# A sorting network on one core: the copy of the low payloads made by ScalarE instead of VectorE

## The edit

From level 8 on (once the first pass has begun) and except in the steps right behind a pass, `compare` no longer copies the low payloads into `held`. ScalarE does it: `keep` waits for VectorE's count to reach the end of the step before (`held_at`), copies, and raises `held_ok`; VectorE's first predicated copy waits for `held_ok`. The mask's instruction now carries the count `kept`. ScalarE's program walks through the same levels in the same order, with the copies back from PSUM of a pass (`passed`) where a pass stands. `low_bit` and `top_bit` move out of VectorE's block so that both can use them, and ScalarE's block stands behind VectorE's in the file, since it reads the list `held_at` that VectorE's block makes.

```diff
-                def compare(pairs, rest, halves):
+                def compare(pairs, rest, halves, away):
...
                     at.need(max(kdone[h] for h in halves))
                     for lo, hi, m, t in spots:
-                        nc.vector.tensor_tensor(m, lo(a), hi(a), ALU.is_gt)
+                        last = nc.vector.tensor_tensor(m, lo(a), hi(a), ALU.is_gt)
                     at.need(max(vdone[h] for h in halves))
-                    for lo, hi, m, t in spots:
-                        last = nc.vector.tensor_copy(t, lo(pay))
+                    if away:
+                        held_at.append(max(vdone[h] for h in halves))
+                    else:
+                        for lo, hi, m, t in spots:
+                            last = nc.vector.tensor_copy(t, lo(pay))
                     kept = at.mark(last)
                     for lo, hi, m, t in spots:
                         nc.vector.tensor_tensor(lo(b), lo(a), hi(a), ALU.min)
                     for r in rest:
                         nc.vector.tensor_copy(r(b), r(a))
                     at.need(kept)
+                    if away:
+                        dve.wait_ge(held_ok, len(held_at))
                     for lo, hi, m, t in spots:
                         last = nc.vector.copy_predicated(lo(pay), m, hi(pay))
...
-                    compare(pairs, rest, (0, 1))
+                    compare(pairs, rest, (0, 1), state["pass"] > 0)
...
-                        compare(make(b0, b1), (), (h,))
+                        compare(make(b0, b1), (), (h,), state["pass"] > 0 and not first)
...
+                def keep(pairs):
+
+                    act.wait_ge(dve_n, held_at[done["steps"]])
+                    for lo, hi, n, o, y in pairs:
+                        last = nc.scalar.copy(aside(o, n, y), lo(pay))
+                    last.then_inc(held_ok, 1)
+                    done["steps"] += 1
+
+                def keep_low(n, to_pass):
+                    for bit in range(n - 2, -1, -1):
+                        if to_pass and bit == 0:
+                            for b0, b1 in HALF:
+                                keep([low_bit(bit, b0, b1)])
+                        else:
+                            keep([low_bit(bit, 0, TOP)])
+
+                for level in range(8, 19):
+                    if level >= 15:
+                        for bit in range(level - 15, 0, -1):
+                            keep(top_bit(bit)[0])
+                        for b0, b1 in HALF:
+                            keep(top_bit(0, b0, b1)[0])
+                    passed()
+                    keep_low(min(level, 14) - 7, True)
+                    passed()
+                    keep_low(7, level < 14 or level == 18)
+                passed()
```

More of the change, by code:

```diff
@@ L132, in gnn_kernel @@
                 "marked", "ends_ok", "typ_ok", "ends_out", "ends_in", "chain_ok", "first_in", "metaw"))
-            k_rdy, v_rdy, k_tr, v_tr, k_ev, v_ev = (sem(n) for n in ("k_rdy", "v_rdy", "k_tr", "v_tr", "k_ev", "v_ev"))
+            k_rdy, v_rdy, k_tr, v_tr, k_ev, v_ev, held_ok = (sem(n) for n in ("k_rdy", "v_rdy", "k_tr", "v_tr", "k_ev", "v_ev", "held_ok"))
+            held_at = []
             HALF = [(0, 8), (8, TOP)]
@@ L145, in gnn_kernel, with low_bit, side, top_bit @@
             PASS_BUF.append(turns % 2)
+            def low_bit(bit, b0, b1):
+                y = 1 << bit
+                def side(k):
+                    return lambda a: a[:, b0:b1, :].rearrange("p b (x two y) -> p (b x) two y", two=2, y=y)[:, :, k, :]
+                return (side(0), side(1), (b1 - b0) * L // 2, b0 * L // 2, y)
+            def top_bit(bit, b0=0, b1=TOP):
+                if bit == 0:
+                    def side(k):
+                        return lambda a: a[:, b0:b1, :].rearrange("p (g two) c -> p g two c", two=2)[:, :, k, :]
+                    return [(side(0), side(1), (b1 - b0) * L // 2, b0 * L // 2, L)], []
+                if bit == 1:
+                    def side(k):
+                        return lambda a: a[:, 0:12, :].rearrange("p (g two h) c -> p g two (h c)", two=2, h=2)[:, :, k, :]
+                    return [(side(0), side(1), 6 * L, 0, 2 * L)], [lambda a: a[:, 12:14, :]]
+                if bit == 2:
+                    return [(lambda a: a[:, 0:4, :], lambda a: a[:, 4:8, :], 4 * L, 0, L),
+                            (lambda a: a[:, 8:10, :], lambda a: a[:, 12:14, :], 2 * L, 4 * L, L)], [lambda a: a[:, 10:12, :]]
+                return [(lambda a: a[:, 0:6, :], lambda a: a[:, 8:14, :], 6 * L, 0, L)], [lambda a: a[:, 6:8, :]]
+            def aside(o, n, y):
+                return held[:, o:o + n].rearrange("p (x y) -> p x y", y=y)
             block = s0.enter_context(nc.Block())
@@ L242, in _ @@
                         last.then_inc(v_tr, 1)
[L244 to L274, removed]
             @block.vector
@@ L321, in compare @@
                         m = swap[:, state["buf"], o:o + n].rearrange("p (x y) -> p x y", y=y)
-                        t = held[:, o:o + n].rearrange("p (x y) -> p x y", y=y)
-                        spots.append((lo, hi, m, t))
+                        spots.append((lo, hi, m, aside(o, n, y)))
                     at.need(max(kdone[h] for h in halves))
                     for lo, hi, m, t in spots:
-                        nc.vector.tensor_tensor(m, lo(a), hi(a), ALU.is_gt)
+                        last = nc.vector.tensor_tensor(m, lo(a), hi(a), ALU.is_gt)
                     at.need(max(vdone[h] for h in halves))
-                    for lo, hi, m, t in spots:
-                        last = nc.vector.tensor_copy(t, lo(pay))
+                    if away:
[3 more added lines that the diff above has]
+                            last = nc.vector.tensor_copy(t, lo(pay))
                     kept = at.mark(last)
@@ L347, in compare @@
                         kdone[h], vdone[h] = k, v
[L349 to L368, removed]
                 def turn(views, halves):
@@ L485, in _, with parts, passed @@
                 dve_at["n"] = at.n
+            @block.scalar
+            def _(act):
+                act.wait_ge(w_tr, 1)
+                nc.scalar.copy(wT[:, 0:3, :].rearrange("p k c -> p (k c)"), psE[0:D, 0:3 * D])
+                nc.scalar.copy(wT[:, 3, :], psE[0:D, 2 * D:3 * D]).then_inc(w_ev, 1)
+                act.wait_ge(w_tr, 2)
+                nc.scalar.copy(wqp[:, 0, :], psP[0:D, 0:T])
+                nc.scalar.copy(wqp[:, 1, :], psP[0:D, 0:T]).then_inc(w_ev, 1)
+                def parts(n, hi, lo, w):
+                    act.wait_ge(pt_mm, 3 * n + 1)
+                    nc.scalar.copy(hi, psP[:, 0:w]).then_inc(pt_hi, 1)
+                    act.wait_ge(pt_mm, 3 * n + 2)
+                    nc.scalar.copy(mid0[:, 0:w], psP[0:T, 0:w])
+                    nc.scalar.copy(hi[T:2 * T], psP[T:2 * T, 0:w]).then_inc(pt_mid, 1)
+                    act.wait_ge(pt_mm, 3 * n + 3)
+                    nc.scalar.copy(lo, psP[0:T, 0:w]).then_inc(pt_out, 1)
+                act.wait_ge(prepb, 1)
+                parts(0, v2[:, 0:D], v2lo[0:T, 0:D], D)
+                for q in range(QB):
+                    n = min(4, NB - 4 * q)
+                    act.wait_ge(pt_tr, q + 1)
+                    nc.scalar.copy(eT[:, 0:n * L], psE[:, 0:n * L]).then_inc(pt_ev, 1)
+                    parts(q + 1, PT[:, 4 * q * L:(4 * q + n) * L], PTlo[0:T, 4 * q * L:(4 * q + n) * L], n * L)
+                done = {"passes": 0, "steps": 0}
+                def passed():
+                    n = done["passes"]
+                    end = n == PASSES - 1
+                    for h, (b0, b1) in enumerate(HALF):
+                        act.wait_ge(k_tr, 2 * n + h + 1)
+                        nc.scalar.copy(keys[PASS_BUF[n] ^ end][:, b0:b1, :], psK[h][:, 0:b1 - b0, :]).then_inc(k_ev, 1)
+                        act.wait_ge(v_tr, 2 * n + h + 1)
+                        nc.scalar.copy((payO if end else pay)[:, b0:b1, :], psV[h][:, 0:b1 - b0, :]).then_inc(v_ev, 1)
+                    done["passes"] += 1
+                def keep(pairs):
[22 more added lines that the diff above has]
+                passed()
+                assert done["steps"] == len(held_at)
```

## What the kernel has to compute

```python
def _hop(emb, head, tail, rel_e, W, N):
    a_input = jnp.concatenate([emb[head], emb[tail]], axis=-1)
    e = jnp.sum(a_input @ W * rel_e, axis=-1)
    e = jax.nn.leaky_relu(e, NEG_SLOPE)
    seg_max = jax.ops.segment_max(e, head, num_segments=N)
    ex = jnp.exp(e - seg_max[head])
    denom = jax.ops.segment_sum(ex, head, num_segments=N)
    alpha = ex / denom[head]
    agg = jax.ops.segment_sum(emb[tail] * alpha[:, None], head, num_segments=N)
    return agg + emb
...
for _ in range(N_HOPS):
    emb = _hop(emb, head, tail, rel_e, W, N)
    norm = jnp.maximum(jnp.linalg.norm(emb, axis=-1, keepdims=True), 1e-12)
    emb = emb / norm
    res = 0.5 * res + emb
```

## The kernel as it stood

| | |
|---|---|
| median of three runs | 5809.42 us (5805.15 to 5809.52) |
| the profiled execution | 5806.54 us, span on the core 5804.8 us |
| VectorE busy | 4227.0 us, 73% of the span, 14510 instructions |
| TensorE busy | 3025.6 us, 52% |
| GpSimd busy | 3349.3 us, 58% |
| ScalarE busy | 1184.5 us, 20%, 4455 instructions |
| VectorE by fortieths of the span (tenths busy) | 8899998677677776777767436777777677776777 |

### One profiled run, no edit

One profiled execution on the slowest core, in us unless ns is written; L12 is line 12 of the kernel. 1 busy time (PEld: TensorE's weight loads), 2 busy tenths in 40 slices (PEclk: granted clock), 3 DMA queues, 4 the chain that ended last, 5 costly groups with the idle time before them and its releaser, 6 DMA issues. The chain is left out here.

```text
span 5804.8 us, 102013 instructions
## 1 busy us (share of the span) xinstructions
PE 3025.6 (52%) x23525; PEld 2371.0 (41%) x23525; DVE 4227.0 (73%) x14510; ACT 1184.5 (20%) x4455; POOL 3349.3 (58%) x3535
## 2 busy tenths in 40 slices
PE   4411100566666665555666555656656656666661
PEld 1111100445544454444455324544545444454451
DVE  8899998677677776767767436777777677776777
ACT  3310000112222122121221331221212212122122
POOL 0000000777777777777777117777777777777770
PEclk9755555677677777777767557777777777777775
DMA  2000001222222222222222212222222222222223
GB/s 62 0 0 0 0 0 38 58 54 53 57 53 53 53 54 56 54 53 54 56 54 53 38 32 54 53 57 54 53 57 54 53 53 53 57 53 53 54 48 67
DMA packets 234922, 269.99 MB, mean 47 GB/s; under 512 B 140893, under 2 KB 149309, under 8 KB 234550
## 3 DMA queue, kind: packets, MB, share of 16 engines
q0 software_dynamic: 112640, 115.57, 10.2%
q1 hardware_dynamic: 121910, 151.13, 8.6%
HBM read 253.57 MB, written 12.88 MB: 46 GB/s over the span
## 5 line engine op out<-in xcount | busy, mean ns | idle before, releaser
L625 POOL DMA_INDIRECT G<-rows,ixs x3520 | 3343.3, 950 | 2301.7 <-DVE ixs L793 1229.6
L791 DVE SCALAR_TENSOR_TENSOR acc<-acc,aS,psY 65x128 f32 x3520 | 1206.7, 343 | 814.0 <-PE psY L689 553.8
L640 PE MATMUL psX<-PT,oht 128*128 x3532 | 945.7, 268 | 1240.1 <-DVE logit L752 1095.1
L689 PE MATMUL psY<-G,wr 128*65 128x128 f32 x7040 | 1305.4, 318 | 166.4 <-DVE acc L791 143.6
L752 DVE CUSTOM_DVE_ANT_0 junk<-psX,G 128x192 f32<-128x192 f32 x3520 | 1158.0, 346 | 276.0 <-DMA G<-rows,ixs 229.5
L640 PEld LDWEIGHTS psX<-PT,oht 128*128 128x128 bf16 x3532 | 411.5, 116 | 1523.0 <-issue 1507.6
L689 PEld LDWEIGHTS psY<-G,wr 128*65 128x65 f32 x7040 | 910.3, 165 | 257.7 <-issue 221.0
L643 PE MATMUL psX<-v2lo,oht 128*128 128x128 bf16 x3532 | 955.0, 270 | 0.0
L642 PE MATMUL psX<-v,oht 128*128 128x128 bf16 x3532 | 953.5, 270 | 0.0
L641 PE MATMUL psX<-PTlo,oht 128*128 x3532 | 933.8, 264 | 0.0
L716 ACT ACTIVATE wr<-G,wS 128x64 f32<-128x64 f32 x3520 | 863.0, 334 | 0.0
(11 more groups left out here) (165 smaller groups left out, 2186.8 us busy)
## 6 DMA issues: line engine op xcount, KB each, us to landing
tb<-types_lin SPq DMA_DIRECT2D x222, 512.0 KB
G<-rows,ixs POOLq DMA_INDIRECT x3520, 2.4
emb<-rows SPq DMA_DIRECT2D x14, 448.0 KB, 6.9
mt<-marks_d SPq DMA_DIRECT2D x110, 48.1 KB
rows<-xin SPq DMA_DIRECT2D x1, 3136.0 KB, 16.2
rows<-emb SPq DMA_DIRECT2D x14, 224.0 KB, 2.4
res<-rows SPq DMA_DIRECT2D x7, 448.0 KB, 6.9
out_dram<-res SPq DMA_DIRECT2D x13, 224.0 KB
```

The lines of the kernel that those rows point to most:

```text
L625: nc.gpsimd.indirect_dma_start(G[:, p, u, L:L + D], None, tab[hop], bass.IndirectOffsetOnAxis(ap=ixs[:, p, u:u + 1], axis=0)).then_inc(gat ...
L640: nc.tensor.matmul(x[:, 0:L], piece, PT[:, bass.ds(first, L)], start=True, stop=False)
L689: nc.tensor.matmul(psY[:, v % 8, :], wr[:, v // 16, v % 16, :], G[:, pq, v, 0:L], start=True, stop=True).then_inc(y_ok, 1)
L791: nc.vector.scalar_tensor_tensor(spot, spot, aS[:, pq, v:v + 1], psY[:, v % 8, :], ALU.mult, ALU.add).then_inc(acc_ok, 1)
```

## Measured

Faster: a run takes 0.92% less time than it did.

| | before | changed |
|---|---|---|
| median | 5808.11 us (4 runs, 5805.15 to 5809.52) | 5752.95 us (4 runs, 5749.83 to 5755.34) |
| ratio | | 0.9908, 95% interval 0.9896 to 0.9921 |
| profiled execution, its span | 5806.54, 5804.8 us | 5755.34, 5753.6 us |
| end of the ordering network | 973.70 + 1.02 = 974.72 us | 921.80 + 1.02 = 922.82 us |
| from there to the end of the span | 4830.1 us | 4830.8 us |

The changed kernel is faster by 55 us, 0.9%. The network lost 51.9 us, and what stands behind it is as long as it was. I forecast 5748 us in a range of 5739 to 5770, with 60 us from the network. Of those, 8 did not come.

What follows compares the result with a forecast made beforehand. VectorE's instruction list bounds the ordering network; gains of 44.1 + 2.1 + 5.6 + 3.5 + 4.6 = 59.9, say 60 us, off 5806.5 give 5746.5; set between that and 2.9 higher, at 5748 us, range 5739 to 5770.

Steps and rivals of the forecast that it cites:

- What bounds the kernel: Ordering network: as long as VectorE's instruction list, so removed instructions shorten execution one for one; time after it unchanged.
- the wait in the 90 whole steps with runs of 2 or more: VectorE before the first predicated copy: waits about 0.045 us for ScalarE, so each step gains 0.49, 44.1 us.
- 70 steps, runs of 4 or more: Whole network steps with runs of 4 or more: each gains 0.49 us, the copy's 0.535 less a 0.045 wait.
- 20 steps, runs of 2: Whole network steps with runs of 2: same 0.49 us gain each, ScalarE's copy taken as 0.94 us.
- the rest: Steps with runs of 1, first and second halves before passes, and top bits: 2.1, 5.6, 3.5 and 4.6 us.
- The rival of a dear hand-off: Each wait for `held_ok` costs 0.26 us, not 0.03; 90 steps give back 20.7 us: 5769 us; chance 0.12.
- The rival of short runs: ScalarE's copy with runs of 2 takes 1.69 us; 20 steps give back 15 us: 5764 us; chance 0.10.
- The rival of ScalarE and VectorE slowing each other: Shared SBUF reads stretch ScalarE's copy: no measurable gain, about 5805 us (0.04), or slower, 5837 or so (0.03).
- the steps with runs of 1: 4 whole steps with longer mask and minimum: ScalarE's chain hides, 4 x 0.53 = 2.1 us gained.
- the first halves: 17 first halves (512) of the last step before a pass: chain hidden, 17 x 0.33 = 5.6 us gained.
- the second halves: 17 second halves (384) before a pass: 0.15 us gained in 10 passes, 0.28 in 7, together 3.5 us.
- the top bits: Their 768 copies, two 512 + 256 steps and first halves gain 4.6 us together; second halves gain nothing.

Runs made afterwards that it cites:

- the run with neighbouring floats: Changed kernel, but in whole steps with runs of 2 or 1 ScalarE copies 896 neighbouring payload floats, payloads wrong; 5759.11 us, one run.

## Review

### Why the prediction was right, and where it was off

**What bounds the kernel** was right: the network is VectorE's list, the span became shorter by what the network lost (51.2 and 51.9 us), and the stretch behind it stayed (4830.1 and 4830.8 us). The median fell by 55.2 us, 3.3 more than the network lost. That lies within the scatter of the part behind the network (last section), so some 3 us of the forecast's nearness to the median, 5748 against 5752.95, are luck.

**The step that was mis-sized** is the wait in the 90 whole steps with runs of 2 or more. It was 0.11 us with runs of 4 or more (3.72 us a step against 3.61 where half the copy left nothing to wait for). I had put it at 0.045 us, with a hand-off of 0.03 and a copy of 0.94, and wrote that the cover is almost used up, so that anything longer is paid in full. It was paid in full. The gains here are sums over all steps, from start to start:

| term | forecast | measured |
|---|---|---|
| 70 steps, runs of 4 or more | 70 x 0.49 = 34.3 | 290.7 - 261.9 = 28.8 |
| 20 steps, runs of 2 | 20 x 0.49 = 9.8 | 120.7 - 114.3 = 6.4 |
| the rest | 15.8 | 51.9 - 35.2 = 16.7 |
| network | 60 | 51.9 |

Of the 8.9 us missing in the 90 steps, the hand-off makes 90 x 0.07 = 6.3, the short runs 20 x 0.09 = 1.8 and three longer waits (below) some 1. That the hand-off is the term shows in the run with the waits swapped: there the step takes 3.654 us, a gain of 4.143 - 3.654 = 0.49 as forecast, and the network lost 974.7 - 915.7 = 59.0 us of the 60. The row that I took the 0.03 from the earlier trace rows was right for an instruction whose own wait ends last, and the order of the waits that I showed ahead of the prediction, `[waits held_ok,dve_n]`, named the one in front first; I did not read it so.

**The rival of a dear hand-off** was thus half true, at 0.10 instead of 0.26 us, and near the reason that I gave for it, two semaphores. My argument against it, that the other wait is over long before, was beside the point: what counts is which of the two is fused with the instruction.

**The rival of short runs** was true by about a tenth: 0.1 ns an element more, not 0.8. I had written that the forecast is wrong if ScalarE's copy depends on the run length; it does, and that cost 1.8 us. The Trainium skill (SBUF — State Buffer, Door 1: The DMA port swizzle) has full speed for two accesses to a line of 16 bytes. The copy with runs of 2 measured 1.03 against 0.94 us, and 0.94 again once its source was contiguous, so here the Trainium skill is close but not exact, and the measurement decides.

**The rival of ScalarE and VectorE slowing each other** fell: VectorE's predicated copies have the same mean, and with half the copy a step loses nothing beyond the removed instruction.

**The halves and the passes** came as reckoned, term by term in sums from start to start: the steps with runs of 1 gave 2.2 us (2.1 forecast), the first halves 5.9 (5.6), the second halves 3.5 (3.5) and the top bits 4.9 (4.6). In passes behind a step with runs of 1 the gain of the second half is cut by ScalarE's payloads. From the end of the first half to the first mask behind the pass it was 527.80 - 523.64 = 4.16 us, with 523.64 the end of that half's second predicated copy:

```profile
522.34 1.30 DVE L344 COPY_PREDICATED pay<-swap,held 128x512 f32<-128x512 uint16 x1
```

In the changed kernel that copy ended at 503.48 + 1.30 = 504.78:

```profile
503.48 1.30 DVE L342 COPY_PREDICATED pay<-swap,held 128x512 f32<-128x512 uint16 x1
...
507.67 1.01 ACT L497 COPY pay<-psV 128x1024 f32<-128x1024 f32 x1 [0.69 <-PE psV L266]
...
508.78 0.43 DVE L319 TENSOR_TENSOR swap<-keys 128x512 uint16<-128x512 bf16 x1 [0.46 <-ACT pay L497]
```

508.78 - 504.78 = 4.00, a gain of 0.16 of the 0.28 removed; I had taken 0.15. The mask starts 0.10 us behind ScalarE's end, and the idle time before it has grown from 0.35 to 0.46: a removed instruction turned into a wait, as forecast for these passes.

**One small thing not forecast:** three first predicated copies of the 90 start 0.45 us behind ScalarE's end instead of 0.10; two of them stand in the view of waits as "issue" and one under ScalarE. Some 1 us in all. The same three are late, by as much, in the repeat of the changed kernel and in the run with neighbouring floats. In the four runs in which the predicated copy itself waits for ScalarE, none of the 90 is: all start 0.03 us behind its end. So the delay goes with the separate wait in front; why it falls on these three stays open.

### What to carry to other kernels

A copy that moves to an idle engine is free only as far as the work left between its earliest start and its first use covers the whole chain, both hand-offs included: here 1.07 us of cover against 1.11 to 1.18, counted from the start of the mask, and 0.45 us more on the chain took the gain away entirely. Where an instruction waits for two things, write the wait that ends last so that it goes with the instruction itself (here: first in the code), and check it in the built order; it was worth 0.07 us a step. Look for short waits from start to start, since an idle column does not show what the end of the record before covers.

### What the runs showed of the hardware

- A wait as an instruction of its own in front of another costs 0.07 us when it ends last (0.10 against 0.03 us from ScalarE's end to VectorE's start, in medians over 70 and 20 steps), and nothing when it ends early.
- ScalarE copies 896 floats from SBUF to SBUF in 0.94 us, and 448 in 0.56. Runs of 2 floats add 0.1 ns an element. VectorE's predicated copy doubles at the same runs (1.10 to 2.15 us), its plain copy of 896 hardly changes (medians of 0.629 us with runs of 4 or more and 0.635 with shorter ones, in the kernel before).
- What stands behind the network is the same program in all nine profiles of these kernels and took 4826.6 to 4836.7 us, with no relation to the change: 10 us of noise, more than the gain of the swap. The network itself repeats to 0.03 us (the changed kernel, twice). A change of this size is read from its stage, not from the sum.
